# A last attention batch with instruction lists of its own, and score turns placed between halves of two projections

## What was changed

Four things change, all in the order of the lists; no arithmetic is altered.

- GpSimd, batch 7: a list `ending` of its own. All four `lower` steps, the deviation of group 2 and both halves of the context of batch 6 come ahead of the gates, places and scatters of group 1.
- GpSimd: the addition of the output bias to batch 7's rows (`bias_add(7)`, L1176) moves from the end of batch 6 to behind the fifth scatter of group 1.
- VectorE, batch 7: a list of its own. The second tile's zeros and lowest come ahead of the residual, the statistics and the variance; `first_until` and `first_owner` come last.
- TensorE: in batches 4 and 6 the turn of the last 104 columns of tile 0 stands between the two halves of the query projection, and in all batches from 1 on that turn of tile 2, where it waits for routing results, stands between the two halves of the output projection. In the closing part, the router product of group 2 is cut in two around a turn of the context.

```diff
--- before.py
+++ after.py
@@ -1182,7 +1182,7 @@
                     pool.tensor_tensor(score[:, s], score[:, s], lowest[:, s].unsqueeze(2).to_broadcast([P, HG, SK]),
                                        ALU.subtract).then_inc(lowered, 1)
 
-                def body(b, first=False, last=False):
+                def body(b, first=False):
                     if not first:
                         context(pool, b - 1, 0)
                     lower(b, 0)
@@ -1190,45 +1190,52 @@
                         rsqrt(2)
                     if b - 1 in FINAL:
                         scatter(pool, FINAL[b - 1], COPIES[2:4])
-                    if not last:
-                        keys(b + 1, 0)
+                    keys(b + 1, 0)
                     if b in FINAL:
                         gates(pool, FINAL[b])
                         fill(pool, FINAL[b])
                     lower(b, 1)
-                    if last:
-                        places(pool, FINAL[b])
-                        scatter(pool, FINAL[b], COPIES[0:1])
-                    elif b in BEGIN:
+                    if b in BEGIN:
                         deviation2(pool, BEGIN[b])
                     if b - 1 in FINAL:
                         scatter(pool, FINAL[b - 1], COPIES[4:6])
                     if not first:
                         context(pool, b - 1, 1)
-                    if last:
-                        deviation2(pool, BEGIN[b])
                     lower(b, 2)
-                    if b in FINAL and not last:
+                    if b in FINAL:
                         places(pool, FINAL[b])
-                    elif not last and not first and b not in FOLLOW:
+                    elif not first and b not in FOLLOW:
                         bias_add(b + 1)
                     if b - 1 in FINAL:
                         scatter(pool, FINAL[b - 1], COPIES[6:8])
                     lower(b, 3)
-                    if not last:
-                        keys(b + 1, 1)
-                    if b in FOLLOW:
+                    keys(b + 1, 1)
+                    if b in FOLLOW and b + 1 < B - 1:
                         bias_add(b + 1)
                     if first:
                         pool.wait_ge(bo_ready, 1)
                         bias_add(b)
                         bias_add(b + 1)
                     if b in FINAL:
-                        if last:
-                            scatter(pool, FINAL[b], COPIES[1:8])
-                        else:
-                            bias_add(b + 1)
-                            scatter(pool, FINAL[b], COPIES[0:2])
+                        bias_add(b + 1)
+                        scatter(pool, FINAL[b], COPIES[0:2])
+
+                def ending(b):
+
+                    k = FINAL[b]
+                    context(pool, b - 1, 0)
+                    lower(b, 0)
+                    lower(b, 1)
+                    deviation2(pool, BEGIN[b])
+                    context(pool, b - 1, 1)
+                    lower(b, 2)
+                    lower(b, 3)
+                    gates(pool, k)
+                    fill(pool, k)
+                    places(pool, k)
+                    scatter(pool, k, COPIES[0:5])
+                    bias_add(b)
+                    scatter(pool, k, COPIES[5:8])
 
                 pool.wait_ge(cleared, 1)
                 rsqrt(0)
@@ -1250,7 +1257,7 @@
                 pool.tensor_copy(earlier[:], earlier_in).then_inc(route_set, 1)
                 for b in range(2, B - 1):
                     body(b)
-                body(B - 1, last=True)
+                ending(B - 1)
 
                 def add_out(s, t):
 
@@ -1373,10 +1380,8 @@
                             off_mean(2)
                         if s == 1 and b in BEGIN:
                             variance2(dve, BEGIN[b])
-                        if (b, s) == (B - 1, 2):
-                            invert_sums(b - 1, 1)
                         sink_zeros(b, s)
-                        if s % QT == 0 and (b, s) != (B - 1, 2):
+                        if s % QT == 0:
                             invert_sums(b - 1, s // QT)
                         find_lowest(b, s)
                         if s == 0 and b in FINAL:
@@ -1386,10 +1391,6 @@
                             batch_stats(dve, b - 2)
                         if (b, s) == (B - 2, 0):
                             first_count(dve)
-                        if (b, s) == (B - 1, 1):
-                            first_until(dve)
-                        if (b, s) == (B - 1, 3):
-                            first_owner(dve)
                         if s == 2 and b in FOLLOW:
                             logit(dve, FOLLOW[b])
                             compare(dve, FOLLOW[b])
@@ -1397,6 +1398,29 @@
                         if s == 3 and b in FOLLOW:
                             choose(dve, FOLLOW[b])
                             lag(dve, FOLLOW[b])
+
+                def ending(b):
+
+                    for t in range(QT):
+                        mask_scores(b, t, False)
+                    sink_zeros(b, 0)
+                    invert_sums(b - 1, 0)
+                    find_lowest(b, 0)
+                    sink_zeros(b, 1)
+                    find_lowest(b, 1)
+                    residual(b - 2)
+                    batch_stats(dve, b - 2)
+                    variance2(dve, BEGIN[b])
+                    invert(dve, FINAL[b])
+                    for t in range(QT):
+                        mask_scores(b, QT + t, False)
+                    invert_sums(b - 1, 1)
+                    sink_zeros(b, 2)
+                    find_lowest(b, 2)
+                    sink_zeros(b, 3)
+                    find_lowest(b, 3)
+                    first_until(dve)
+                    first_owner(dve)
 
                 for i in range(2):
                     sums(i, *(QT * b for b in X_PARTS[i]))
@@ -1418,8 +1442,9 @@
                 body(1)
                 dve.memset(stand[:], 0.0).then_inc(route_set, 1)
                 dve.tensor_copy(base, first_row).then_inc(based, 1)
-                for b in range(2, B):
+                for b in range(2, B - 1):
                     body(b)
+                ending(B - 1)
                 invert_sums(B - 1, 0)
                 context(dve, B - 1, 0)
                 hand_out_count(dve, 1)
@@ -1575,13 +1600,17 @@
                             mm = pe.transpose(ps_misc[:, c * SQ + t * P:c * SQ + (t + 1) * P], xn[:, t, c * P:(c + 1) * P], ident)
                     mm.then_inc(xT_done, 1)
 
+                def project_q_of(b, g):
+                    pe.wait_ge(xT_copied, b + 1)
+                    for c in range(DC):
+                        mm = pe.matmul(ps_misc[:, g * SQ:(g + 1) * SQ], wqs[:, c, g * P:(g + 1) * P], xnT[:, c, :],
+                                       start=(c == 0), stop=(c == DC - 1))
+                    if g == DC - 1:
+                        mm.then_inc(q_done, 1)
+
                 def project_q(b):
-                    pe.wait_ge(xT_copied, b + 1)
                     for g in range(DC):
-                        for c in range(DC):
-                            mm = pe.matmul(ps_misc[:, g * SQ:(g + 1) * SQ], wqs[:, c, g * P:(g + 1) * P], xnT[:, c, :],
-                                           start=(c == 0), stop=(c == DC - 1))
-                    mm.then_inc(q_done, 1)
+                        project_q_of(b, g)
 
                 def scores(b, g, first):
                     if g == 0:
@@ -1646,13 +1675,17 @@
                                               ctxn[:, b % 2, t, g * HG:(g + 1) * HG, :].rearrange("p h n -> p (h n)"), ident)
                     mm.then_inc(ctxT_done, 1)
 
+                def project_o_of(b, t):
+                    pe.wait_ge(ctxT_copied, b + 1)
+                    for g in range(DC):
+                        mm = pe.matmul(ps_misc[:, t * D:(t + 1) * D], ctxnT[:, g, t * P:(t + 1) * P], wos[:, g, :],
+                                       start=(g == 0), stop=(g == DC - 1))
+                    if t == QT - 1:
+                        mm.then_inc(wo_done, 1)
+
                 def project_o(b):
-                    pe.wait_ge(ctxT_copied, b + 1)
                     for t in range(QT):
-                        for g in range(DC):
-                            mm = pe.matmul(ps_misc[:, t * D:(t + 1) * D], ctxnT[:, g, t * P:(t + 1) * P], wos[:, g, :],
-                                           start=(g == 0), stop=(g == DC - 1))
-                    mm.then_inc(wo_done, 1)
+                        project_o_of(b, t)
 
                 def project_bias():
 
@@ -1686,11 +1719,14 @@
                     turn_p(b, 0, first)
                     if b not in FOLLOW:
                         turn_p_end(b, 0, first)
-                    if not first and not last:
-                        project_q(b + 1)
                     if b in FOLLOW:
+
+                        project_q_of(b + 1, 0)
                         pe.wait_ge(lg_copied, FOLLOW[b] + 1)
```

(10 more changed lines are left out.)

## The computation

```python
q, k, v = layernorm(x) @ wq + bq, ctx @ wk + bk, ctx @ wv + bv   # 16 heads of 16
score = einsum('bhqd,bhkd->bhqk', q, k) / sqrt(16) * mask
score = where(score == 0, -1e9, score)
x = x + tanh(g0) * (softmax(score) @ v @ wo + bo)
xf = layernorm(x)
top_p, top_i = top_k(softmax(xf @ router_w + router_b), 2)        # gates: top_p / sum(top_p)
expert_out[e] = (silu(xf @ w1[e]) * (xf @ w3[e])) @ w2[e]
x = x + tanh(g1) * sum_e gates[e] * expert_out[e]
```

## Where the time went without the edit

| what | value |
|---|---|
| median time of 3 runs | 480.32 us (479.6 to 480.8) |
| time of the profiled execution | 479.43 us |
| its span in the trace | 477.6 us |
| busy over the span: PE, DVE, ACT, POOL | 96%, 79%, 64%, 41% |
| granted TensorE clock, mean of the span | 0.992 of full speed |
| 113 to 120 us: PE busy, clock | 6.63 of 7.00 us, 1.00 |
| 120 to 150 us: PE, DVE, POOL busy, clock | 23.76, 20.80, 21.67 of 30.00 us, 0.89 |
| 150 to 190 us: PE, DVE busy, clock | 39.66, 33.94 of 40.00 us, 1.00 |
| 240 to 477 us: PE busy, clock | 231.87 of 237.00 us, 1.00 |

### Its profile

One profiled execution on the slowest core, in us unless ns is written; L12 is line 12 of the kernel. 1 busy time (PEld: TensorE's weight loads), 2 busy tenths in 40 slices (PEclk: granted clock), 3 DMA queues, 4 the chain that ended last, 5 costly groups with the idle time before them and its releaser, 6 DMA issues.

```text
span 477.6 us, 11535 instructions
## 1 busy us (share of the span) xinstructions
PE 457.7 (96%) x3720; PEld 432.3 (91%) x3720; DVE 376.1 (79%) x849; ACT 306.8 (64%) x768; POOL 197.3 (41%) x208
## 2 busy tenths in 40 slices
PE   8989999999779999999999999999999999999995
PEld 6768987878668999999999999999999999999894
DVE  2699897888955888886888878888878878887771
ACT  2455564564346766885777757777776776776782
POOL 4669974678782061630245423302302312311312
PEclk9999999999979999999999999999999999999999
DMA  8619998862123112222124223113212202202211
GB/s 258 170 37 378 383 414 330 315 256 71 41 86 97 45 35 57 46 58 36 14 35 90 34 60 47 20 26 47 23 23 45 22 23 34 22 14 35 24 11 24
DMA packets 33824, 45.22 MB, mean 95 GB/s; under 512 B 10211, under 2 KB 30427, under 8 KB 33541
## 3 DMA queue, kind: packets, MB, share of 16 engines
q1 hardware_dynamic: 25999, 35.21, 22.0%
q0 software_dynamic: 6704, 9.04, 11.4%
q10 hardware_dynamic: 1072, 0.35, 0.4%
HBM read 32.92 MB, written 21.82 MB: 115 GB/s over the span
## 4 chain that ended last, share of the span: by engine, by line
PE 63%; DVE 20%; ACT 5%; issue 5%; POOL 4%; ACTq 1%; DVEq 1%; POOLq 0%
PE ps_rows L1802 18%; PE ps_wide L1822 6%; PE ps_probT L1802 6%; PE ps_wide L1631 6%; PE ps_misc L1822 6%; DVE w_lo L1440 6%; DVE w_lo L1436 3%; PE ps_misc L1653 3%; PE ps_rows L1851 2%; PE ps_misc L1582 2%; DVE ps_rows L1445 2%; DVE hid_lo L1449 2%; PE ps_probT L1608 2%; ACT hid_hi L1037 2%; PE ps_wide L1862 2%
## 5 line engine op out<-in xcount | busy, mean ns | idle before, releaser
L1264 POOL DMA_INDIRECT out_x<-y_out,meta x35 | 63.9, 1825 | 190.7 <-ACT y_out L1059 185.7
L1440 DVE TENSOR_TENSOR w_lo<-w,w_hi 128x512 fp32r<-128x512 f32 x152 | 104.2, 685 | 13.7 <-issue 6.6
L1802 PE MATMUL ps_rows<-xt_hi,w_hi 128*128 128x256 f32 x384 | 110.6, 288 | 0.2 <-DVE xt_lo L1454 0.2
L1802 PE MATMUL ps_rows<-xt_hi,w_lo 128*128 128x256 f32 x384 | 108.6, 283 | 0.0
L1802 PE MATMUL ps_rows<-xt_lo,w_hi 128*128 128x256 f32 x384 | 108.6, 283 | 0.0
L1008 ACT CAST w_hi<-w 128x512 fp32r x152 | 95.2, 627 | 4.2 <-issue 4.0
L1802 PEld LDWEIGHTS ps_rows<-xt_hi,w_hi 128*128 128x128 f32 x384 | 73.6, 192 | 0.4 <-DVE xt_lo L1454 0.4
L1802 PEld LDWEIGHTS ps_rows<-xt_lo,w_hi 128*128 128x128 f32 x384 | 73.6, 192 | 0.0
L1802 PEld LDWEIGHTS ps_rows<-xt_hi,w_lo 128*128 128x128 f32 x384 | 73.6, 192 | 0.0
L1022 ACT ACTIVATE act_g<-ps_rows 128x256 f32<-128x256 f32 x96 | 37.3, 389 | 30.2 <-PE ps_rows L1802 25.0
L1449 DVE TENSOR_TENSOR hid_lo<-ps_rows,hid_hi 128x256 fp32r<-128x256 f32 x96 | 40.5, 422 | 16.0 <-ACT hid_hi L1037 16.0
(11 more groups left out here) (245 smaller groups left out, 1155.5 us busy)
## 6 DMA issues: line engine op xcount, KB each, us to landing
grouped<-in_pad SPq DMA_DIRECT2D x1, 10296.0 KB
w<-in_L_ffn_w SPq DMA_DIRECT2D x8, 1024.0 KB, 12.3
w2s<-in_L_ffn_w SPq DMA_DIRECT2D x4, 1024.0 KB, 13.6
xg<-grouped SPq DMA_DIRECT2D x16, 256.0 KB, 2.7
out_x<-xall SPq DMA_DIRECT2D x8, 256.0 KB, 10.3
xall<-in_x SPq DMA_DIRECT2D x1, 1024.0 KB, 12.2
xall<-in_x SPq DMA_DIRECT2D x1, 768.0 KB, 7.5
ctxT<-in_ctx_t SPq DMA_DIRECT2D x2, 308.0 KB, 5.1
```

What stands on the lines that cost most here:

```text
L1264: pool.indirect_dma_start(out, bass.IndirectOffsetOnAxis(ap=meta[:, s % 2, t, E:E + 1].bitcast(U32), axis=0), y_out[:, s % 2, t, :], None, ...
L1440: dve.tensor_tensor(w_lo[:, f % NB], unit_weights(e, f), w_hi[:, f % NB].bitcast(F32), ALU.subtract).then_inc(w_lo_done, 1)
L1802: mm = pe.matmul(ps_gu[f % NB][:, m, 0:n], lhs, rhs[:, a, c, 0:n], start=(k == 0), stop=(k % (3 * DC) == 3 * DC - 1), skip_group_check=True)
```

## On the chip

The kernel now needs 1.6% less time.

The kernel after the change takes 472.11 us (median of 4 runs, 471.56 to 473.68) against 480.06 us for the kernel before (4 runs, 479.6 to 480.8): a ratio of 0.9837, with a 95% interval of 0.9823 to 0.9851, or 7.95 us less. The profiled execution of after is the slowest of its four, 473.68 us; the four had mean granted clocks of 0.994, 0.994, 0.998 and 0.996. So its trace shows less of the gain than the medians do. The experiments ran in two sets of their own, each beside its own runs of the kernel before, whose medians were 479.83 and 479.95 us. Where one is set against after, it is by medians, and where the difference is small also by the ratios to the runs beside it, with the uncertainty that their intervals give.

What follows compares the result with a forecast made beforehand. TensorE was taken to set the time, nearly full from 74 us except in batch 7. Context (3.5 to 4 us), clock (some 1.5) and split projections (perhaps 0.5) summed to about 5.7 us: 474.6 us, range 472.2 to 477.8.

Steps and rivals of the forecast that it cites:

- The main cause: Batch 7: TensorE stands still 3.58 us until GpSimd, held up by its own list, scales batch 6's context.
- The context's term: Batch 7: context near 130.5 us rather than 133.9, tile 2 lowered near 132.5 rather than 136.6; about 3.5 to 4 us.
- the bias addition: GpSimd's 1.26 us addition inside VectorE's zeros of tile 0, which took 4.06 us instead of 0.8, goes away.
- VectorE's own new order: Batch 7: tile 1's lowest on VectorE comes some 2 us earlier.
- The split projections: Routing batches on TensorE: they hide idle gaps of 0.4 to 0.7 us, worth perhaps 0.5 us in all.
- The clock step: Batch 7: with idle under 1 us TensorE's clock stays up, giving back up to 2.6 us, some 1.5 beyond ScalarE waits.
- the whole price of the slow clock: Slow TensorE rows between 133.93 and 140.5 us: up to 2.6 us to give back if the clock stays up.
- The expert slots follow one for one: After batch 7: the expert slots move with TensorE's start by the same amount.
- The strongest way to the other side: Group 1's scatters end at 149 us or later, slot 1's rows arrive late, engines hinder each other; kernel ends at 482 us.

## Review

### Why the prediction was right and where it was off

The direction and the main mechanism were right; the size was too small, and one step, the clock, did not go as forecast in the traced execution. Forecast were 474.6 us, 5.7 us less, and measured were 472.11 us, 7.95 us less, just under the low end of the range (472.2).

**The main cause** was named: in batch 7 TensorE stood still for 3.58 us until GpSimd had scaled the context of batch 6, and GpSimd had routing work ahead of it. With GpSimd's and VectorE's new lists alone the kernel took 473.55 us against 479.83, 6.3 of the 7.95 us, and TensorE no longer waited for the context. With gates, places and one scatter put back ahead of the context it took 476.17 us, 4.1 us more than the kernel after the change.

**The context's term was too small.** The forecast moved it from 133.9 to about 130.5 us, and it was ready at 128.81, 5.07 us earlier instead of 3.4. GpSimd's own list gives 3.06 us of that, about what the forecast had; VectorE's 2.41 us were missing (the multiplication itself took 0.40 us longer). The forecast named the bias addition, which GpSimd ran inside the 4.06 us that VectorE's zeros of the first tile took, but did not carry it to the context. With that addition alone put back, the zeros went from 2.45 to 4.08 us and the kernel took 473.85 us, 1.7 us more than the kernel after the change (2.2 us by the ratios to the runs beside it, uncertain by 1.5). VectorE's own new order, also named in the forecast ("some 2 us earlier" for tile 1), is not shown to have given anything: with the old order the kernel took 472.77 us, 0.7 us more and within the uncertainty of the runs, and its context was ready 0.68 us later.

**The split projections were mis-sized.** The forecast gave them 0.5 us in all. They took TensorE's waits for the exponential of the last columns from 4.4 us in 12 waits to 2.3 us in 6 between 60 and 150 us, and TensorE was 2.25 us ahead at tile 2 of batch 6. The forecast named gaps of 0.4 to 0.7 us, and their sum was not carried to the total. TensorE's edits alone (both splits and the cut router product) gave 1.7 us (478.13 against 479.83), and 1.4 us on top of the other lists; no run took the cut router product apart.

**The clock step failed in the profiled execution.** The forecast let the clock stay up if the idle time shrank to under 1 us, and it counted on 1.5 us from this. The wait was 1.41 us, and the clock was at half from 131.0 to 134.5 us (1.2 instead of 2.4 GHz), where before it was so from 132.4 to 139.2 us. From the turn of the context to the first product of the first expert slot it took 15.29 us instead of 16.11, so 0.82 us came back, and the cut router product is in that too. With zeros multiplied on TensorE in its waits the clock stayed full, this stretch took 13.30 us, 2.81 us less than before, and the first product came at 142.00 us instead of 144.16: the whole price of the slow clock, up to 2.6 us in the forecast, was of the right size. The Trainium skill (TensorE: Matmul & The Clock Gate, "What's actually happening") has the half rate as the default state, which activity lifts; the traces agree: 1.00 with the zeros multiplied against 0.50 without, at the same place. The profiled execution was the slowest of its four, and its 5.75 us lie by chance next to the forecast of 5.7: there the context gave more than forecast and the clock less.

**The expert slots follow one for one**, as forecast: 5.88 us at their first product, 6.1 us at the span's end.

**The strongest way to the other side did not come about.** Group 1's scatters were to end at 149 us or later, and their rows to reach slot 1 too late. The last was issued at 145.85 us, where before it was 145.72, because the lowering of tiles 2 and 3 ahead of them had moved forward too (129.25 us instead of 135.42). TensorE turned slot 1's rows in at 156.47 us instead of 162.42, with no wait in front of it.

### What to carry to other kernels

Work without a near consumer belongs behind the work that the limiting engine waits for, in the same list. Before pricing such a move, look also at what it takes out of the way of a neighbour engine: a hidden 1.3 us addition on GpSimd cost VectorE 1.6 us, and the kernel 1.7 by medians. A lead on one engine can be spent again in a wait for its next producer: TensorE's lead of 2.25 us in batch 6 was worth 1.4 to 1.7 us of time. So measure the parts alone and together, and count small repeated gaps before calling them small. One trace is one execution: after's was 1.6 us above its median, and a stretch at the slow clock in it need not be in the others.

### What was not expected of the hardware

In several traces a stretch at 1.2 GHz followed short waits of TensorE: in the kernel after the change, behind waits of 1.41 us for the context and 0.41 us for a lowered tile in batch 7; with TensorE's edits alone, behind one of 1.71 us in batch 6 (clock 0.58 over 119 to 123 us). The same wait is not always followed by one: after the change a wait of 1.33 us in batch 6 left the clock at 1.00, and with VectorE's old list, the same instructions up to there, one of 1.32 us was followed by half the clock from about 118.1 to 121.5 us (0.57 over 118 to 122 us). So getting TensorE ahead of its producers can have a price beyond the wait itself: the kernel with TensorE's edits alone ran at a mean clock of 0.987 in its traced execution, under the 0.992 of before, while being faster.

Where the slow stretch falls decides what it costs. In the run with VectorE's old list it fell in batch 6: TensorE came to tile 2 1.6 us later than after the change, and its wait for the context was 0.48 us instead of 1.41; its first expert product began at 142.53 us. With the stretch behind the wait for the context, as after the change, it began at 144.16 us, and with none at all, zeros being multiplied in the waits, at 142.00 us.

VectorE also gave way to GpSimd for longer than one instruction. With the bias addition put back, zeros that take 0.79 us elsewhere began at 118.96 us and took 4.08 us, through a lowering and the bias addition of GpSimd that began at 119.53 and 121.11 us.
